# Key and value rows by indirect gather, two PSUM banks for the convolutions, tokens from the lower state

**Profiler page.** One profiled execution on the slowest core, in us unless ns is written; L12 is line 12 of the kernel. 1 busy time (PEld: TensorE's weight loads), 2 busy tenths in 40 slices (PEclk: granted clock), 3 DMA queues, 4 the chain that ended last, 5 costly groups with the idle time before them and its releaser, 6 DMA issues. The chain is left out here.

```text
span 3263.7 us, 44866 instructions
## 1 busy us (share of the span) xinstructions
PE 3114.8 (95%) x13012; PEld 1733.9 (53%) x13013; DVE 2197.0 (67%) x4104; ACT 2008.9 (62%) x3348; POOL 317.3 (10%) x578
## 2 busy tenths in 40 slices
PE   5999999999999999999999968699999899999998
PEld 2344444444444444444444348555555688888886
DVE  3899999999999999999999755633322234433334
ACT  3999999999999999999999822033322111111111
POOL 0000000000000000000000012022222111211111
PEclk8999999999999999999999955599999999999999
DMA  4000000000000000000000034044433211221111
GB/s 142 14 25 25 25 21 24 20 25 25 25 25 21 24 20 25 25 25 24 21 24 20 23 118 159 20 130 134 129 109 103 97 65 65 101 93 64 64 65 52
DMA packets 105669, 180.61 MB, mean 55 GB/s; under 512 B 28922, under 2 KB 42443, under 8 KB 105100
## 3 DMA queue, kind: packets, MB, share of 16 engines
q1 hardware_dynamic: 92172, 135.83, 12.8%
q0 software_dynamic: 13440, 44.05, 4.2%
HBM read 112.04 MB, written 67.80 MB: 55 GB/s over the span
## 5 line engine op out<-in xcount | busy, mean ns | idle before, releaser
L344 PE MATMUL Y<-xs,conv_w 128*128 128x512 f32 x1024 | 514.5, 625 | 31.1 <-ACT xs L526 15.5
L744 DVE TENSOR_TENSOR pair<-hT 128x800 f32<-128x800 f32 x512 | 482.0, 981 | 7.1 <-ACT hT L556 5.2
L570 ACT ACTIVATE pair<-pair,vectors 128x800 f32<-128x800 f32 x512 | 476.6, 955 | 5.3 <-DVE pair L744 0.5
L402 PE MATMUL Z<-pair,w 128*64 128x400 f32 x2048 | 445.6, 524 | 5.0 <-ACT r L577 4.9
L1607 ACT ACTIVATE region<-ffn_GU 128x512 f32<-128x512 f32 x80 | 47.9, 599 | 534.8 <-PE ffn_GU L1555 485.0
L344 PEld LDWEIGHTS Y<-xs,conv_w 128*128 128x128 f32 x1024 | 175.9, 191 | 277.4 <-issue 176.3
L577 ACT ACTIVATE r<-Z,vectors 128x400 f32<-128x400 f32 x512 | 300.9, 588 | 9.9 <-PE Z L402 2.0
L1642 DVE TENSOR_TENSOR ffn_hid_lo<-region,ffn_hid_hi 128x512 fp32r<-128x512 f32 x80 | 55.4, 692 | 373.7 <-ACT ffn_hid_hi L1617 373.7
L354 PE MATMUL Y<-xc,conv_w 128*128 128x512 f32 x512 | 280.4, 629 | 3.4
L694 DVE SCALAR_TENSOR_TENSOR gated<-th,Y 64x512 f32<-64x512 f32 x256 | 177.0, 691 | 147.8 <-ACT th L519 145.9
L1376 PE MATMUL ffn_RGU<-region,ffn_x_T 128*128 x704 | 257.7, 489 | 1.5 <-ACT ffn_x_T L1400 1.5
(11 more groups left out here) (193 smaller groups left out, 5255.3 us busy)
## 6 DMA issues: line engine op xcount, KB each, us to landing
y_d<-ffn_y SPq DMA_DIRECT2D x88, 256.0 KB, 2.5
sim_d<-sim_rows SPq DMA_DIRECT2D x64, 200.0 KB, 1.9
idx_all<-idx_d SPq DMA_DIRECT2D x64, 200.0 KB, 2.7
h_d<-h SPq DMA_DIRECT2D x64, 160.0 KB, 2.0
ffn_h_in<-h_d SPq DMA_DIRECT2D x40, 256.0 KB, 2.9
xn_d<-ffn_xn SPq DMA_DIRECT2D x40, 256.0 KB, 2.1
region<-xn_d SPq DMA_DIRECT2D x10, 1024.0 KB, 8.9
region<-h_d SPq DMA_DIRECT2D x10, 1024.0 KB, 11.1
```

What stands on the lines that cost most here:

```text
L344: pe.matmul(Y[:, 0:D], conv_w[:, l, m, :], xs[:, e, 2 * m:2 * m + D], start=(m == 0), stop=False)
L402: mm = pe.matmul(Z[c % 2][PG * m:PG * m + PG, 0:CW], w2[:, :], pair[:, c, :, HALF * m:HALF * m + HALF], start=True, stop=True)
L570: act.activation(pair[:, c, :, :], pair[:, c, :, :], ACT.Relu, bias=b1).then_inc(pair_done, 1)
L744: dve.tensor_tensor(pair[:, c, :, :], hT[:, CH * c:CH * c + CH].unsqueeze(2).to_broadcast(shape), hT[:, :].unsqueeze(1).to_broadcast(shape ...
```

**Starting point.**

| What | us |
|---|---|
| Time, median of 3 runs | 3268.43 (3268.08 to 3268.84) |
| The profiled execution's own time | 3265.63 |
| Its span in the profile | 3263.7 |
| TensorE (PE) busy | 3114.8 (95%) |
| VectorE (DVE) busy | 2197.0 (67%) |
| ScalarE (ACT) busy | 2008.9 (62%) |
| GpSimd (POOL) busy | 317.3 (10%) |

**Computes.**

```python
# tokens, one image: x is 64 channels x 512
x = relu(batchnorm(upsample(enc)))
for l in range(4):
    y1, y2 = split(conv1d(x, conv_ws[l], taps=5))
    c = soft_sign(cond_ws[l] @ enc_rep + cond_bs[l])
    x = sigmoid(y1) * (y2 + c) + x
h = out_w @ x + out_b                      # 80 x 512
# attention over the 80 tokens
xn = layernorm(layernorm(h)) * gamma + beta
hid = xn @ W1.T                            # 80 x 128
pair = relu(hid[:, None] - hid[None] + b1)
sim = relu(pair @ W2.T + b2) @ W3.T + b3   # 80 x 80, diagonal set to 0
top_idx = top_k(sim, 8)
q, k, v = split(xn @ Wqkv.T + bqkv)        # 32 heads of 2
attn = softmax(q k / sqrt(2)) over the 8 picked keys alone
h = h + layernorm(h) + (attn v) @ Wout.T + bout
# then: h = h + experts(layernorm(h))
```

**Modification.**

- The indices stay in SBUF. Keys and values of an image are written to DRAM (`kv_d`, one buffer for even and one for odd images), and GpSimd fetches the picked rows with eight indirect transfers, one for each rank, in four groups of two; the comparison and the eight one-hot products go. The products with keys and values read `picked` in SBUF in place of PSUM.
- `Y`, `th` and `gated` become two each, for even and odd images. `G` shrinks to one bank, and the product for query, key and value goes into `X`.
- The token projection reads the lower copy of the state, so the copy to the upper half after the last layer goes.
- The lists of pieces are put in a new order on all engines, with other lags.

```diff
+    def round_of(n, o, lag):
+        return n + (o - lag) // 2
 # SyncE
-    sp.dma_start(idx_d, idx[:, :])
-    sp.dma_start(idx_all[:, :, :], idx_d.partition_broadcast(S))
+    sp.wait_ge(qkv_done, b + 1)
+    sp.dma_start(kv_d[e], qkv[:, e, KQ:3 * KQ]).then_inc(kv_out, 16)
 # GpSimd
+    def gather(part, lag):
+        b, e, present = image(n, o, lag)
+        if present:
+            if part == 0:
+                pool.wait_ge(idx_done, b + 1)
+                pool.wait_ge(kv_out, 16 * b + 16)
+                at_least(pool, pv_done, b - 1)
+                pool.tensor_tensor(carry[:, :], ident[0:1, 0:1], ident[0:1, 0:1], ALU.mult)
+            for r in range(TOPK // 4 * part, TOPK // 4 * part + TOPK // 4):
+                pool.indirect_dma_start(picked[:, e, r, :], None, kv_d[e],
+                                        bass.IndirectOffsetOnAxis(idx[:, e, r:r + 1], 0)).then_inc(picked_in, 16)
-    off_diagonal(lag=2)
-    inverse_root(lag=0)
+    off_diagonal(lag=-1)
+    gather(0, lag=-1)
+    gather(1, lag=-1)
+    inverse_root(lag=-3)
+    gather(2, lag=-1)
+    gather(3, lag=-1)
 # TensorE
-    pe.matmul(Y[:, 0:D], conv_w[:, l, m, :], xs[:, e, 2 * m:2 * m + D], start=(m == 0), stop=False)
+    pe.matmul(Y[e][:, 0:D], conv_w[:, l, m, :], xs[:, e, 2 * m:2 * m + D], start=(m == 0), stop=False)
-    pe.wait_ge(x_top, L * b + L)
-    pe.matmul(C[0:S, 0:D], tok_w[:, :], xs[0:CC, e, 2:2 + D], start=True, stop=True)
+    pe.wait_ge(x_bot[e], L * round_of(n, o, lag) + L)
+    pe.matmul(C[0:S, 0:D], tok_w[CC:, :], xs[CC:, e, 1:1 + D], start=True, stop=True)
-    for r in range(TOPK):
-        mm = pe.matmul(G[0:S, r // 4, 128 * (r % 4):128 * (r % 4) + 128], pick[:, r, :],
-                       qkv[:, e, KQ:3 * KQ], start=True, stop=True)
 # ScalarE, in its list
-    top_copy(3, lag=-1)
 # VectorE
-    dve.tensor_scalar(pick[:, :, :], idx_all[:, :, :].rearrange("j i r -> j r i"), key_no[:, 0:1],
-                      None, ALU.is_equal).then_inc(pick_done, 1)
-    dve.wait_ge(g_done, b + 1)
-    dve.tensor_tensor(prod[:, :, :], gk[:, :, 0:KQ], ...
+    dve.wait_ge(picked_in, 16 * TOPK * b + 16 * TOPK)
+    dve.tensor_tensor(prod[:, :, :], picked[:, e, :, 0:KQ], ...
 # VectorE's list after, from the search to the product with the keys
+    top_eight(lag=1)
+    add_residual(lag=2)
+    gated_product(1, lag=-2)
+    residual_add(1, lag=-2)
+    diff(6, lag=0)
+    moments(lag=-1)
+    variance(lag=-1)
+    diff(7, lag=0)
+    qkv_bias(lag=0)
+    normalise(lag=-1)
+    reciprocal(0, lag=-3)
+    first_shifted(lag=-3)
+    reciprocal(1, lag=-3)
+    gated_product(2, lag=-2)
+    soften(lag=-3)
+    residual_add(2, lag=-2)
+    diff(0, lag=-1)
+    key_product(lag=1)
```

More of the change, by code:

```diff
@@ L77, in tokens_and_attention @@
         cond_w = sb("cond_w", [CC + 1, L * CC])
-        tok_w = sb("tok_w", [CC, S])
+        tok_w = sb("tok_w", [2 * CC, S])
         w1 = sb("w1", [128, KD, HF])
@@ L96, in tokens_and_attention @@
         xc = sb("xc", [128, 2, L, D])
-        th = sb("th", [128, D])
-        gated = sb("gated", [128, D])
+        th = sb("th", [128, 2, D])
+        gated = sb("gated", [128, 2, D])
         h = sb("h", [S, D])
@@ L120, in tokens_and_attention @@
         top = sb("top", [S, TOPK])
-        idx = sb("idx", [S, TOPK], U32)
-        idx_all = sb("idx_all", [S, S, TOPK], U32)
-        pick = sb("pick", [S, TOPK, S])
+        idx = sb("idx", [S, 2, TOPK], U32)
+        picked = sb("picked", [S, 2, TOPK, 2 * KQ])
+        carry = sb("carry", [1, 1])
         prod = sb("prod", [S, TOPK, KQ])
@@ L134, in tokens_and_attention @@
         h1 = sb("h1", [S, D])
-        Y = ps("Y", [128, 512])
+        Y = [ps("Y0", [128, 512]), ps("Y1", [128, 512])]
         C = ps("C", [128, 512])
@@ L140, in tokens_and_attention @@
         W = ps("W", [128, 512])
-        G = ps("G", [128, 2, 512])
+        G = ps("G", [128, 512])
         X = ps("X", [128, 512])
         sim_d = nc.dram_tensor("sim_d", (128, CW), F32, kind="Internal").ap()
-        idx_d = nc.dram_tensor("idx_d", (S, TOPK), U32, kind="Internal").ap()
+        kv_d = [nc.dram_tensor(f"kv_d{k}", (S, 2 * KQ), F32, kind="Internal").ap() for k in range(2)]
         tok_w_in, att_w_in, later_in = sem("tok_w_in"), sem("att_w_in"), sem("later_in")
@@ L153, in tokens_and_attention @@
         enc_in = [sem("enc_in0"), sem("enc_in1")]
-        up_done, cond_done, conv_done, tok_done = sem("up_done"), sem("cond_done"), sem("conv_done"), sem("tok_done")
+        up_done, cond_done, tok_done = sem("up_done"), sem("cond_done"), sem("tok_done")
+        conv_done, th_done, gated_done, x_bot, x_top, xc_top = [
+            [sem(f"{k}{e}") for e in range(2)] for k in ("conv_done", "th_done", "gated_done", "x_bot", "x_top", "xc_top")]
         up_top_done, up_bot_done, fifth_done = sem("up_top_done"), sem("up_bot_done"), sem("fifth_done")
-        x_top, x_bot, xc_top, crep_done = sem("x_top"), sem("x_bot"), sem("xc_top"), sem("crep_done")
+        crep_done = sem("crep_done")
         abs_done, abs1_done, recip_done, soft_done = sem("abs_done"), sem("abs1_done"), sem("recip_done"), sem("soft_done")
-        th_done, gated_done = sem("th_done"), sem("gated_done")
         h_done, ln_chain, veps_done, rstd_done = sem("h_done"), sem("ln_chain"), sem("veps_done"), sem("rstd_done")
@@ L164, in tokens_and_attention @@
         sim_rows_done, sim_out, sim_back, sim_done = sem("sim_rows_done"), sem("sim_out"), sem("sim_back"), sem("sim_done")
-        top_done, idx_done, idx_out, idx_back = sem("top_done"), sem("idx_done"), sem("idx_out"), sem("idx_back")
-        pick_done, g_done = sem("pick_done"), sem("g_done")
+        top_done, idx_done, kv_out = sem("top_done"), sem("idx_done"), sem("kv_out")
+        picked_in = sem("picked_in")
         prod_done, score_done, smax_done = sem("prod_done"), sem("score_done"), sem("smax_done")
@@ L206, in _ @@
             for dst, src in [(cond_w[:, :], t["cond_w"]), (up_w[:, :, :], t["up_w"]), (vectors[:, :], t["vectors"]),
-                             (conv_w[:, :, :, :], t["conv_w"]), (tok_w[:, :], t["tok_w"])]:
+                             (conv_w[:, :, :, :], t["conv_w"]), (tok_w[CC:, :], t["tok_w"])]:
                 sp.dma_start(dst, src).then_inc(tok_w_in, 16)
@@ L221, in load_input @@
                     if present and not (isinstance(b, int) and b < 2):
-                        sp.wait_ge(up_done, b - 1)
-                        sp.wait_ge(cond_done, b - 1)
-                        sp.dma_start(enc[0:CC, e, :], row(t["xT"], b)).then_inc(enc_in[e], 16)
+                        free, src = b - 1, row(t["xT"], b)
+                        sp.wait_ge(up_done, free)
+                        sp.wait_ge(cond_done, free)
+                        sp.dma_start(enc[0:CC, e, :], src).then_inc(enc_in[e], 16)
                 def similarity_out(lag):
@@ L241, in similarity_back, with keys_out @@
                                              ).then_inc(sim_back, 16)
-                def index_out(lag):
+                def keys_out(lag):
                     b, e, present = image(n, o, lag)
                     if present:
[L246 to L253, removed]
+                        sp.wait_ge(qkv_done, b + 1)
+                        sp.dma_start(kv_d[e], qkv[:, e, KQ:3 * KQ]).then_inc(kv_out, 16)
                 def store_h1(lag):
@@ L259, in store_h1 @@
                         sp.dma_start(row(t["h1"], b), h1[:, :]).then_inc(h1_free, 16)
+                keys_out(lag=2)
+                store_h1(lag=4)
+                similarity_out(lag=2)
                 similarity_back(lag=2)
[L262 to L266, removed]
+                load_input(lag=-2)
             schedule(sp, step)
@@ L311, in _ @@
         def _(pe):
-            pe.wait_ge(consts, 3)
+            pe.wait_ge(consts, 2)
             pe.wait_ge(tok_w_in, 16 * 5)
@@ L329, in upsample @@
                     if present:
-                        at_least(pe, gated_done, L * b)
+                        pe.wait_ge(enc_in[e], 16 * round_of(n, o, lag) + 16)
+                        at_least(pe, gated_done[e], L * round_of(n, o, lag))
                         for s in range(2):
-                            mm = pe.matmul(Y[:, s * T:s * T + T], up_w[:, s, :], enc[0:CC, e, :], start=True, stop=True)
+                            mm = pe.matmul(Y[e][:, s * T:s * T + T], up_w[:, s, :], enc[0:CC, e, :], start=True, stop=True)
                         mm.then_inc(up_done, 1)
@@ L351, in conv_cond @@
                         else:
-                            pe.wait_ge(xc_top, (L - 1) * b + l)
+                            pe.wait_ge(xc_top[e], (L - 1) * round_of(n, o, lag) + l)
                         pe.wait_ge(crep_done, L * b + l + 1)
-                        pe.matmul(Y[:, 0:D], conv_w[:, l, 2, :], xc[:, e, l, :], start=False,
-                                  stop=True).then_inc(conv_done, 1)
+                        pe.matmul(Y[e][:, 0:D], conv_w[:, l, 2, :], xc[:, e, l, :], start=False,
```

(185 more changed lines are left out.)

51 lines of the change are left out of this document (3 added, 48 removed).

**Estimate beforehand.** TensorE was taken to bound the attention stage at 28.57 us an image; with its products gone, 27.1 us was expected, saving 1.5 us an image, 96 us over 64 images, for 3172 us (range 3138 to 3222).

**Outcome.** New time over old: 0.9893, so faster.

The kernel takes 3231.11 us (median of 4 runs, 3228.16 to 3232.72) against 3268.26 us (4 runs, 3257.34 to 3268.84): a ratio of 0.9893, with a 95% interval of 0.9871 to 0.9915. That is 37 us faster where 96 us were forecast, and outside the range. The profiled execution took 3232.72 us, its span is 3231.0 us.

A forecast was written before the change was run, and what follows sets the result against it.

The forecast's parts named there:

- What bounds the part before: Attention stage, 400 to 1600 us: TensorE sets the pace, busy 1191.93 of 1200 us, one image every 28.57 us.
- The terms taken away: Per image, TensorE loses 1.84 us of one-hot products, leaving 26.73; ScalarE loses one 0.63 us copy, leaving 26.60.
- The floor of 27.1 us an image: Attention stage: TensorE and ScalarE ask for about the same, neither can be filled entirely, so 27.1 us an image.
- ScalarE's wait for the convolutions: ScalarE idles 1.34 us an image, only about half behind the convolutions (21.5 us over 42 images).
- The gathers: Eight indirect transfers an image on nearly idle GpSimd, 0.99 us each as in the expert stage, some 8 us.
- strongest way to the other side: Eight issues plus landing overrun the search-to-keys-product distance by over 2 us; 29.5 us an image, about 3328 us.
- the inverse root sits between two halves of the gathers: On GpSimd, the inverse root that the normalisation waits for sits between two halves of the gathers; no size given.

**Why the prediction was wrong.**

**The main cause.** The change made the kernel 37 us faster in place of the 96 us forecast, because GpSimd works through its queue in order, and the inverse root of the layer norm, which used to stand in an empty queue, now stands behind four gathers. In the image read closely the variance was ready at 1064.92 us, and the root began at 1066.62, right behind the fourth gather. VectorE waits 1.18 us for it in every image, and TensorE and ScalarE wait behind VectorE. With the root moved one gather forward, and nothing else changed, the kernel took 3174.46 us: 57 us less, and 2.5 us from the forecast. That it came so close is in part luck: two things that the forecast did not count go opposite ways there, three stops of GpSimd (some 10 us in all) and a pipeline that fills 18 us sooner (the first image's last addition starts at 127.2 in place of 145.6 us).

**What bounds the part before** was right. TensorE was busy for 1191.93 of 1200 us, and taking the one-hot products off it (1.84 us of 28.57 an image) freed it: afterwards it is busy for 1106.47 us of the same stretch.

**The terms taken away** were of the right kind, but their sizes are not borne out. The eight one-hot products went, and so did one of four copies on ScalarE (168 in 42 images before, 128 in about as many after). But TensorE's busy time fell by more than the 1.84 us an image forecast: its share of the window times the distance between images is 28.4 us before and 25.8 after, for a reason not followed up. With the root behind three gathers ScalarE's comes to 26.2 us where 26.60 were forecast. The floor of 27.1 us an image, set by judgement above those 26.60 us, came out: with the root behind three gathers the images follow each other after 27.05 us in the median. As the engines' terms were off, and VectorE still waits 0.24 us for the root there, the close agreement is in part luck. ScalarE's wait for the convolutions, 21.5 us over 42 images, is 0.51 us an image and so 38% of the 1.34 us that it idled, not about half; and 1.47 us an image, unrounded, make 94 us and not 96.

**The gathers** cost GpSimd 1.0 us each, as estimated from the expert stage, and the product with the keys waited for one only twice in the whole run (21.5 us), in the last two images. The forecast feared the wrong meeting point. Its strongest way to the other side was that the gathers land too late for that product; that did not happen.

**The step that failed** is the sentence that the inverse root sits between two halves of the gathers. It named the place and gave it no price: the 27.1 us an image hold no term for VectorE's wait. Most of the price could be had from the trace of the kernel before: four gathers at the 0.99 us of the expert stage and 27.7/88 = 0.31 us of issue each are 5.2 us, and the root's own 0.69 us comes on top, 5.9 in all, which is more than VectorE has to do between the indices and the normalisation. VectorE's pieces there (the residual, a gated product and its sum, two differences, the moments and the variance, the bias of query, key and value) end 5.3 us after GpSimd set out on the gathers (1060.87 us in the image looked at), while the root begins after 5.75 and ends after 6.48 us. The estimate falls short of that because the fourth gather took 1.39 us and a small operation runs ahead of the first. A distance of 27.99 in place of 27.1 us makes 0.89 x 64 = 57 us.

**A term that was not foreseen** are three stops of over 3 us ahead of a first gather, one in every 128 gathers. The distances between images there are 32.66, 31.48 and 31.79 us, together 12 us above the regular ones. Against these 69 us stand some that the forecast did not count either: the pipeline fills faster, and the last addition of the first image starts at 129.2 in place of 145.6 us, 16 us sooner. That makes 53 of the 59 us by which the measured time lies above the forecast; the other 6 were not followed up.

**What was shown, and what not.** Two more gathers ahead of the root made the kernel 224 us slower (one run, with TensorE's granted clock down from 0.99 to 0.93), one fewer made it 57 us faster, and half the gathers with the root still behind four left the distance between images at 27.96 us; so the cause is shown to be the order in the queue and not the amount of gather work. What lengthens the fourth gather, or the root when it stands in its place (1.41 us in place of 0.73), is not known. What each other part of the change is worth alone (the second bank, the token projection from the lower state, the new lists) was not tried: that the saving stems from the products taken off TensorE is read from the traces.

**What to carry to other kernels.**

When an almost idle engine is given a block of work, look up what small pieces it already serves: a piece that had no queue gets one, and its consumer's distance must be held against the time of everything that now stands ahead of it, not against its own time. With TensorE, VectorE and ScalarE over nine tenths busy and each in need of the result, a wait on one of them came through almost whole here: with the root one gather forward the wait fell by 0.97 us an image (57.6/42 to 17.6/44) and the distance between images by 0.94. Where the queue is in order, place the short piece at the moment its input is ready and let the long block close around it.

**What the runs showed of the hardware.**

- A gather of 80 rows of 512 bytes kept GpSimd busy for 0.91 us (median; up to 1.66) with 0.30 us to the next one, and landed 2.4 us after its issue (median; 2.2 to 3.6). The Trainium skill ("Perfetto Trace Analysis", the section on SWDGE DMA instructions) says that the interval the profiler shows there ends when the descriptors are written, not when the data has moved; the trace agrees, with 0.91 us against 2.4 us.
- After every 128 gathers of picked rows the next one, the first of an image, started 3.6 us after the instruction ahead of it, in place of 0.48. It goes by their number, since with half as many an image it came half as often, at image 32 in place of 16, 32 and 48. The indirect transfers of the expert stage had no such stop: in the changed kernel none began more than 0.4 us after the instruction ahead of it. What it is, no run shows.
- TensorE's granted clock fell behind idle stretches of 3.67 us, of 3.48 us with two more gathers ahead of the root, and of 2.46 us with one fewer (there the pair of products below took 2.08 us too); it did not fall behind one of 1.06 us. In the changed kernel, TensorE's timeline in one of the images with a stop and then in the next one without:

```profile
1011.12 0.50 PE L383 MATMUL X<-ident,xn 80*128 80x80 f32 x4 [3.67 <-DVE xn L719]
...
1012.55 2.08 PE L365 MATMUL Y<-xc,conv_w 128*128 128x512 f32 x2
...
1040.05 0.49 PE L383 MATMUL X<-ident,xn 80*128 80x80 f32 x4 [1.06 <-DVE xn L719]
...
1041.29 1.12 PE L365 MATMUL Y<-xc,conv_w 128*128 128x512 f32 x2
```

And two windows, one ahead of the slow pair of products and one over it:

```profile
1011.50:1012.00 0.50, 0.50 (x10) 0.16 (x8) 0.50 (x1) 0.35 (x2) 0.20 (x2) 1.00 0.00 0
1012.50:1015.50 3.00, 3.00 (x10) 0.80 (x6) 2.73 (x4) 1.96 (x4) 2.34 (x3) 0.50 0.10 28
```

The granted clock from 1012.5 to 1015.5 us is 0.50, the lower of the two levels (1.2 GHz of 2.4). A pair of products that takes 1.12 us at the full clock then takes 2.08. The Trainium skill ("TensorE: Matmul & The Clock Gate", the section on HAM oscillation) describes this: a gap between bursts of products lowers the clock, and the next burst begins at the lower one. The traces agree on the fall, with 2.08 against 1.12 us, and differ on the start: this burst began at the full clock, its transposes taking 0.50 us against 0.49, and the granted clock was still 1.00 up to 1012.0 us.
